# Another order of split and unsplit steps within a tile: a two-layer interaction network on one core

### What is the reference?

```python
z0 = jnp.einsum('bid,bjd->bdij', x0, x0).reshape(B, D, F0 * F0)
cur0 = jax.nn.relu(jnp.einsum('bdk,kl->bld', z0, W0))
next_h, direct0 = jnp.split(cur0, 2, axis=1)
z1 = jnp.einsum('bid,bjd->bdij', x0, next_h).reshape(B, D, F0 * Fk)
cur1 = jax.nn.relu(jnp.einsum('bdk,kl->bld', z1, W1))
result = jnp.sum(jnp.concatenate([direct0, cur1], axis=1), axis=-1)
h = jnp.concatenate([result, dense_ctx], axis=1)
h = jnp.maximum(h @ W_top1 + b_top1, 0.0)
h = jnp.maximum(h @ W_top2 + b_top2, 0.0)
y = h @ W_top3
```

### Which lines change?

The order of a tile's events changes, for the later tiles and for the first two. A split step now opens layer 1 of a later tile, so its first matmul starts the accumulation, and it waits for the accumulator. The copy of the direct maps is a function of its own, put later for tile 0. Ten small matmuls are added at event 10, and those of a slot come before its work. The gathers of the second half block start three slots later.

```diff
-TILE_EVENTS = "FVR0F0FV0HTVWFF"
-FIRST_EVENTS = "FFR0F0FF0FKTWFF"
+TILE_EVENTS = "WFR0V0FV0HTVFFF"
+FIRST_EVENTS = "FFR0F0FW0WKTFFF"
...
-GATHER_AT = {30: 0, 54: 2}
+GATHER_AT = {33: 0, 54: 2}
...
-AWAKE_AT = {-2: 7, 1: 5}
+AWAKE_AT = {-2: 7, 1: 5, 10: 10}
...
                 act.activation(zh[0:r, half(e), 0:n * COLS], src, ACT.Square).then_inc(high0_ready, 1)
+                if e == first["R", 1]:
+                    keep_maps(0, i)
                 act.activation(src, src, ACT.Square).then_inc(squared, 1)
...
                 act.activation(hid[NEXT:P, tile % 2, :], a[0:NEXT], ACT.Relu).then_inc(hid_ready, 1)
+                if tile > 0:
+                    keep_maps(tile, i)
+
+            def keep_maps(tile, i):
+
                 if tile >= QUARTERS and tile % QUARTERS == 0:
                     act.wait_ge(direct_feats, tile // QUARTERS + i)
-                act.activation(dims_of(0, tile)[NEXT:P], a[NEXT:P], ACT.Relu).then_inc(direct_ready, 1)
+                act.activation(dims_of(0, tile)[NEXT:P], acc[tile % 2][NEXT:P], ACT.Relu).then_inc(direct_ready, 1)
...
             def high1(e, i):
                 _, tile, c = events[e]
+                wait_acc(e, i)
...
-                                  zh[:, half(e), n * COLS:(n + 1) * COLS], start=False, stop=False)
+                                  zh[:, half(e), n * COLS:(n + 1) * COLS],
+                                  start=(opens(e) and n == 0 and w is w1h), stop=False)
...
             def slots_of(e, i):
+                if e in AWAKE_AT:
+                    stay_awake(AWAKE_AT[e], acc[1][:, 0:P])
                 if kind_of(e - LAG0) == "0":
                     low0(e - LAG0, i)
...
-                if e in AWAKE_AT:
-                    stay_awake(AWAKE_AT[e], acc[1][:, 0:P])
```

### Where does the old version spend its time?

One profiled execution on the slowest core, in us unless ns is written; L12 is line 12 of the kernel. 1 busy time (PEld: TensorE's weight loads), 2 busy tenths in 40 slices (PEclk: granted clock), 3 DMA queues, 4 the chain that ended last, 5 costly groups with the idle time before them and its releaser, 6 DMA issues.

```text
span 780.9 us, 10685 instructions
## 1 busy us (share of the span) xinstructions
PE 761.4 (97%) x2970; PEld 511.0 (65%) x2970; DVE 696.5 (89%) x642; ACT 496.0 (64%) x670; POOL 590.0 (76%) x421
## 2 busy tenths in 40 slices
PE   6989999999999999999999999999999999999998
PEld 6745566666766776666666667667666667666665
DVE  7787999989899999998999898998999999998984
ACT  2556566767666766666677666667766667766652
POOL 6777488888888888888888888888888884433353
PEclk9999999999999999999999999999999999999999
DMA  8499999989999799997999979998998979999690
GB/s 284 102 227 224 239 258 254 244 205 219 254 250 247 191 227 239 252 262 195 259 238 243 250 171 232 248 254 217 255 276 205 250 200 253 237 245 267 193 286 14
DMA packets 70622, 178.96 MB, mean 229 GB/s; under 512 B 22406, under 2 KB 27482, under 8 KB 70339
## 3 DMA queue, kind: packets, MB, share of 16 engines
q1 hardware_dynamic: 61251, 176.22, 89.6%
q0 software_dynamic: 9344, 2.41, 2.6%
HBM read 175.92 MB, written 2.63 MB: 229 GB/s over the span
## 4 chain that ended last, share of the span: by engine, by line
PE 80%; POOL 7%; ACT 4%; DVE 3%; DMA 3%; issue 2%; SPq 1%; POOLq 0%; ACTq 0%
PE psum L1063 33%; PE psum L1112 11%; PE psum L1075 9%; PE psum L1119 6%; PE psum L1046 6%; POOL zl L588 5%; PE psum L1082 4%; ACT zh L860 3%; PE psum L1018 2%; DMA products<-x_dram 2%; PE psum L1040 2%; PE psum L1026 2%; DVE products L678 1%; POOL rows L579 1%; PE psum L1158 1%
## 5 line engine op out<-in xcount | busy, mean ns | idle before, releaser
L678 DVE TENSOR_TENSOR products<-products,psum 128x1024 f32<-128x1024 f32 x320 | 381.1, 1214 | 18.1 <-DMA products<-x_dram 9.7
L588 POOL TENSOR_TENSOR zl<-products,zh 128x1024 fp32r<-128x1024 f32 x120 | 288.9, 2409 | 98.6 <-ACT zh L860 97.2
L579 POOL DMA_INDIRECT rows<-tbl_dram,ids_now x292 | 297.4, 1018 | 78.0 <-issue 70.1
L1063 PE MATMUL psum<-products,w 128*128 128x512 f32 x664 | 311.4, 594 | 2.4 <-DVE products L678 2.4
L860 ACT CAST zh<-products 128x1024 fp32r<-128x1024 f32 x154 | 157.8, 1045 | 89.4 <-DVE products L678 89.1
L1063 PEld LDWEIGHTS psum<-products,w 128*128 128x128 f32 x664 | 125.6, 189 | 108.2 <-issue 91.2
L854 ACT ACTIVATE zh<-psum 128x1024 fp32r<-128x1024 f32 (+1 forms) x128 | 117.3, 916 | 98.0 <-PE psum L1046 97.9
L686 DVE TENSOR_TENSOR zl<-psum,zh 128x1024 fp32r<-128x1024 f32 x96 | 117.0, 1219 | 14.4 <-ACT psum L855 14.4
L1112 PE MATMUL psum<-zh,w1h 128*128 128x512 f32 x276 | 121.2, 439 | 0.0
L855 ACT ACTIVATE psum<-psum 128x1024 f32<-128x1024 f32 (+1 forms) x128 | 116.3, 908 | 0.8
L1112 PE MATMUL psum<-zh,w1l 128*128 128x512 f32 x276 | 108.2, 392 | 0.0
(11 more groups left out here) (90 smaller groups left out, 575.1 us busy)
## 6 DMA issues: line engine op xcount, KB each, us to landing
products<-x_dram SPq DMA_DIRECT2D x320, 256.0 KB, 6.3
products<-x_dram SPq DMA_DIRECT2D x640, 128.0 KB, 6.5
rows<-tbl_dram,ids_now POOLq DMA_INDIRECT x292, 5.0
x_dram<-xrows SPq DMA_DIRECT2D x31, 80.0 KB
products<-small_dram SPq DMA_DIRECT2D x1, 1600.0 KB, 6.8
w<-w_dram SPq DMA_DIRECT2D x1, 1280.0 KB, 12.6
top<-top_dram SPq DMA_DIRECT2D x2, 512.0 KB
products<-w0a_dram SPq DMA_DIRECT2D x1, 448.0 KB, 7.5
```

The lines of the kernel that those rows point to most:

```text
L579: pool.indirect_dma_start(rows[:, f * DIM:(f + 1) * DIM], None, tables[f], bass.IndirectOffsetOnAxis(ap=ids_now[:, f:f + 1], axis=0)).then ...
L588: pool.tensor_tensor(zl[:, lo(e), :], products[:, prod(e), :], zh[:, half(e), :].bitcast(F32), ALU.subtract).then_inc(low_p, 1)
L678: dve.tensor_tensor(to, to, hid[:, tile % 2:tile % 2 + 1, :].to_broadcast([P, PAIR, COLS]), ALU.mult).then_inc(multiplied, 1)
L1063: ins = pe.matmul(acc[tile % 2], w1[:, c + n, :], products[:, prod(e), n * COLS:(n + 1) * COLS], start=(opens(e) and n == 0), stop=(closes ...
```

### What were the times without the change?

| | |
|---|---|
| median of 3 runs | 779.88 us (778.63 to 783.58) |
| profiled execution | 782.73 us, span 780.9 us |
| TensorE busy | 761.4 us, 97% |
| VectorE busy | 696.5 us, 89% |
| GpSimd busy | 590.0 us, 76% |
| ScalarE busy | 496.0 us, 64% |
| HBM read | 175.92 MB, 229 GB/s over the span |
| TensorE's granted clock | 0.998 of full speed |

### What was expected?

TensorE, busy for 97% of the span, was taken to bound the kernel. Twelve tiles at 1.2 us more gave about +14 us, less 1 to 2 us from the start: 792 us, with a range of 777 to 798.

### Faster or slower?

Slower: a run takes 2.8% more time than it did.

The changed kernel takes 804.03 us (median of 4 runs, 802.09 to 806.44) against 781.73 us for the kernel before in the same comparison: a ratio of 1.0282, with a 95% interval of 1.0242 to 1.0323. It is slower, by more than the range allowed.

What follows compares the result with a forecast made beforehand.

Steps and rivals of the forecast that it cites:

- The circle through ScalarE, GpSimd and TensorE: Later tiles: ScalarE about 3.2 us, GpSimd's run 14.3, TensorE 5.5, restart about 0.3; 23.4 us a tile, 1.2 over before.
- The number twelve: Tiles that wait for GpSimd's subtraction before the change (4.3 us together) and remain after it, giving about +14 us.
- Tiles with tower work: In these tiles about 2 us more of TensorE's work would hide the longer circle, so they add no loss.
- The start would give back 1 to 2 us: First two tiles: each swaps an unsplit step (1.72 us) for a split one (1.4); small matmuls fill a gap.
- The strongest other side, 774 us: Event 11's subtraction gets 0.8 us more room; with an early GpSimd run all its waits vanish; chance of faster 0.18.

### Why was the prediction wrong in size and right in its cause?

The prediction said 792 us with a range of 777 to 798. The time was 804.03 us against 781.73 for the kernel before, a ratio of 1.0282 (1.0242 to 1.0323): the direction was right and the loss almost twice the forecast.

**The main cause: GpSimd's four subtractions of a tile became one unbroken run, and TensorE waits for its end.** Before, the first stood at event 1, 4.6 us behind the last subtraction of the tile before and 5.1 us ahead of the three at 7, 9 and 11. At event 4 all four come in a row, with four gathers between them, 14.24 us. TensorE's waits for them rose from 4.3 to 18.0 us. Two comparisons carry this. With the gathers kept out of the slots between the second, third and fourth subtraction the kernel took 784.48 us, a ratio of 1.0046 (1.0006 to 1.0087): the run was 2.3 us shorter and 1.8 us of waits were left. With VectorE's split step put back at event 12, so that of the new order of the later tiles only the move to event 4 remained, it took 833.75 us, a ratio of 1.0654; with the old order of the later tiles and the new start, 1.0033 (0.999 to 1.0076). So the move to event 4 costs, and VectorE's step at event 0 pays part of it back: with it TensorE reaches the next tile's selection 5.4 us after GpSimd's run ends (327.28 to 332.66), and without it after 6.6 us (335.16 to 341.80), in the one tile of each that was looked at. In the kernel of 833.75 us the gathers of the second half block also start three slots later than in the kernel with the old order, and this comparison doesn't part that from the move.

Point by point:

- *The circle through ScalarE, GpSimd and TensorE would take 23.4 us a tile, 1.2 us more than before, in twelve tiles, 14 us.* Right: eleven of them took about 23.4 us, 1.1 to 1.3 us more, and the twelfth 0.2 us more; together 12.9 us. (The terms given for the circle, 3.2, 14.3, 5.5 and 0.3, add up to 23.3.) The number twelve was partly luck: it was read from twelve waits of the kernel before, one of which stood in the tail behind the last tile, while one of the twelve tiles had not waited.
- *Tiles with tower work would hide the run behind about 2 us more of TensorE.* **This step failed.** It held for event `N`, whose other tiles took 23.53 us against 23.49. It did not for `M`: its six tiles went from 24.19 to 25.07 us, 5.3 us in all. The low half of event 11 is multiplied two slots later, and `M` occupies one of these slots, so the unsplit step of event 12 falls behind the wait for GpSimd and adds its 1.72 us to the circle: 23.4 plus 1.7 is 25.1 us. With `M` moved behind that step an `M` tile took 24.4 us (24.7 from R to R) and no longer waited; the total of that run, 800.85 us, is too uncertain (1.0144 to 1.0331) to show the gain.
- *Nothing was said of the rows of the next block.* One tile of 27.65 us, 4.2 us too long, had VectorE idle for 1.88 us until a gather landed, 7.6 us after its issue, and then held by a small copy of 3.03 us instead of 0.17, beside a subtraction of GpSimd. With the gathers ended sooner that tile took 23.57 us and had neither, though another small copy took 1.67 us, so the two together are its cause; their shares are not shown apart. That kernel was slower all the same, 821.45 us; over 300 to 375 us its chain of waits lay on gathers for 43.7%. A landing of 7.6 us is not out of the ordinary: in the kernel before the median was 5.0 us and the longest 8.9.
- *The start would give back 1 to 2 us.* It gave nothing that lasts: tile 1 began 1.7 us sooner, and by tile 4 that was gone (0.1 us left).
- *The strongest other side, 774 us: more room for event 11's subtraction and an early run, so that all waits vanish.* The room was there, and the run was not early: it begins only after ScalarE's squares and rounding behind event 0's selection, 3.7 us after that selection began (309.31 to 313.04). With the first subtraction back at event 1 and VectorE's step still at event 0, most tiles without tower took 21.75 us, but others grew by up to 3 us and the kernel took 809.3 us.

In sum 12.9 + 5.3 + 4.2 + 0.2 - 0.1 is 22.5 us, where the prediction had 14 less 1 to 2. Tiles with `M` and the one long tile, 9.5 us, are what it lacked, and the start's 1 to 2 us are what it counted in vain.

### What carries over to other kernels?

Where an engine works through its list in order, count everything between two results that another engine waits for, side work such as gathers included: moving one job next to others can make a run of it, though no engine gets more to do. Then follow the circle through all engines separately for each kind of tile, as one inserted event can move a step from in front of the wait to behind it. And where the list sets the pace, bringing its side work forward may only move the delay: here gathers ended sooner cured one tile and slowed the others.

### What did the runs show of the hardware?

VectorE's subtraction of two operands in SBUF took longer where GpSimd was subtracting at the time. In the kernel before, with its step at event 12, close to GpSimd's last subtraction, its median was 2.375 us; in the changed kernel at event 0, away from them, 1.225 us, for the same shape. These are the durations of L700 in the kernel before and in the changed one (ns, minimum, median, maximum):

```profile
L700 DVE TENSOR_TENSOR zl<-products,zh x34: 1216/2375/3393, 55.6 to 765.2; 128x1024 fp32r<-128x1024 f32 x34
```

```profile
L700 DVE TENSOR_TENSOR zl<-products,zh x36: 1201/1225/2082, 50.4 to 778.5; 128x1024 fp32r<-128x1024 f32 x36
```

The longer time went with the overlap and not with the place in the tile. In the kernel before, 30 of the 34 began while a subtraction of GpSimd was under way, and each of these ended 1.08 or 1.09 us after GpSimd's, which is nearly a whole undisturbed subtraction; the other four took 1.22 to 1.23 us. With VectorE's step back at event 12 and GpSimd's first subtraction kept at event 4, most of them hardly met one of GpSimd's, and the median was 1.219 us.

With the two subtractions side by side, at events 0 and 1, one of VectorE's took 4.14 us. It too ended 1.09 us after GpSimd's, though by the records it had begun 0.66 us before it. Nine others in that run that began 0.67 to 1.17 us before GpSimd's took their usual 1.22 to 1.28 us. The Trainium skill, SBUF — State Buffer, section Who interferes with whom, says that a VectorE instruction with two SBUF inputs contends with a GpSimd instruction that reads SBUF. The trace agrees, with 2.375 against 1.225 us. The same section of the Trainium skill says that the order of issue decides which of the two blocks. In the kernel before it was the later one, VectorE's, that took longer; in the tile with 4.14 us it was the one that the records show as the earlier, and they show starts and not issues, so the runs don't settle this.

VectorE was busy for 21 us less in the changed kernel (696.5 to 675.4 us), and the kernel was no faster for it: TensorE's recurring wait was for GpSimd.
